# Attention scores with transformed keys, computed on 64 by 64 quarters of the TensorE array into one score buffer

**Profiler page.** One profiled execution on the slowest core, in us unless ns is written; L12 is line 12 of the kernel. 1 busy time (PEld: TensorE's weight loads), 2 busy tenths in 40 slices (PEclk: granted clock), 3 DMA queues, 4 the chain that ended last, 5 costly groups with the idle time before them and its releaser, 6 DMA issues.

```text
span 547.9 us, 13139 instructions
## 1 busy us (share of the span) xinstructions
PE 486.1 (89%) x4145; PEld 360.1 (66%) x4145; DVE 388.1 (71%) x1337; ACT 344.1 (63%) x935; POOL 309.4 (56%) x451
## 2 busy tenths in 40 slices
PE   6999899999999999998989876569898898889985
PEld 5466565666566565665656423269888798789985
DVE  5698988768998979989989995525645556553422
ACT  2656766887877867768755541136666657664664
POOL 5143347555468687786785852564445545554455
PEclk8999999999999999999999977865999979985898
DMA  9928000000000000000000002121221111221110
GB/s 236 175 61 192 2 1 0 2 2 1 2 2 16 16 17 17 15 17 16 16 18 26 25 31 55 45 62 45 57 55 44 41 39 44 60 55 39 49 41 2
DMA packets 36172, 22.47 MB, mean 41 GB/s; under 512 B 13648, under 2 KB 33855, under 8 KB 36104
## 3 DMA queue, kind: packets, MB, share of 16 engines
q1 hardware_dynamic: 30264, 14.70, 12.0%
q0 software_dynamic: 4960, 6.45, 3.9%
q10 hardware_dynamic: 880, 0.48, 0.5%
HBM read 13.07 MB, written 9.27 MB: 41 GB/s over the span
## 4 chain that ended last, share of the span: by engine, by line
PE 54%; DVE 23%; issue 9%; POOL 6%; ACT 3%; another core or an unknown queue 3%; DMA 1%; POOLq 0%; DVEq 0%; ACTq 0%
PE bank L1651 19%; PE bank L1637 8%; PE bank L1588 5%; PE bank L1485 5%; DVE mx L1168 3%; PE bank L1577 3%; PE bank L1506 3%; PE bank L1556 3%; DVE sm L1176 2%; PE bank L1412 2%; POOL rows_hbm L620 2%; POOL pn L644 2%; DVE bd L1190 2%; DVE topi L961 2%
## 5 line engine op out<-in xcount | busy, mean ns | idle before, releaser
L644 POOL TENSOR_TENSOR pn<-pe_,rs 128x256 f32<-128x256 f32 x128 | 78.1, 631 | 101.5 <-DVE rs L1179 93.4
L664 POOL DMA_INDIRECT out<-bt,zs x63 | 62.2, 988 | 61.5 <-DVE bt L1308 45.0
L1305 DVE SCALAR_TENSOR_TENSOR bt<-bank,zs 128x64 f32<-128x64 f32 x91 | 25.6, 281 | 82.0 <-PE bank L1651 64.2
L620 POOL DMA_INDIRECT rows_hbm<-rowb,posu x64 | 65.0, 1015 | 31.2 <-issue 17.2
L1485 PE MATMUL bank<-bd,aa 128*64 128x128 f32 x1024 | 70.0, 279 | 0.6 <-ACT aa L780 0.6
L1485 PEld LDWEIGHTS bank<-bd,aa 128*64 128x64 f32 x1024 | 54.8, 136 | 19.3 <-issue 15.8
L787 ACT ACTIVATE pe_<-sc 128x512 f32<-128x512 f32 x64 | 40.6, 634 | 42.4 <-DVE sc L1171 42.3
L1588 PE MATMUL bank<-pt,bt 128*128 128x256 f32 x256 | 65.9, 380 | 0.3 <-ACT zs L800 0.3
L1168 DVE TENSOR_REDUCE mx<-bank 128x8 f32<-128x512 f32 x64 | 43.8, 684 | 16.6 <-PE bank L1485 16.0
L1588 PEld LDWEIGHTS bank<-pt,bt 128*128 128x128 f32 x256 | 43.6, 190 | 3.8 <-issue 0.5
L864 ACT ACTIVATE aa<-bank,wrec 128x128 f32<-128x128 f32 x112 | 34.7, 401 | 17.8 <-PE bank L1637 15.6
(11 more groups left out here) (299 smaller groups left out, 1148.1 us busy)
## 6 DMA issues: line engine op xcount, KB each, us to landing
zs<-rows_hbm SPq DMA_DIRECT2D x91, 66.0 KB
wloc<-in_L_conv_w_local SPq DMA_DIRECT2D x2, 1152.0 KB, 8.9
rows_hbm<-zrow SPq DMA_DIRECT2D x1, 1914.0 KB, 15.0
x_sb<-in_x SPq DMA_DIRECT2D x3, 512.0 KB, 10.7
wloc<-in_L_ffn_W SPq DMA_DIRECT2D x2, 512.0 KB, 6.6
rows_hbm<-rowb,posu POOLq DMA_INDIRECT x64
out<-bt,zs POOLq DMA_INDIRECT x63
wrec<-in_w2b SPq DMA_DIRECT2D x1, 520.0 KB, 4.1
```

What stands on the lines that cost most here:

```text
L620: nc.gpsimd.indirect_dma_start(out=rows_hbm, out_offset=bass.IndirectOffsetOnAxis(ap=posu[:, t:t + 1], axis=0), in_=rowb[:, t], in_offset= ...
L644: ins = nc.gpsimd.tensor_tensor(pn[:, v % 2, :].rearrange("p (a y k c) -> p a k y c", a=PAIRS, k=2, c=WSZ)[:, :, k], pe_[:, v % 2].rearran ...
L664: nc.gpsimd.indirect_dma_start(out=out, out_offset=bass.IndirectOffsetOnAxis(ap=idx_j, axis=0), in_=ob[:, j % LANES], in_offset=None, boun ...
```

**Old kernel.**

- time, median of 3 runs: 485.87 us (484.5 to 489.73)
- span of the profiled execution, on its page: 547.9 us, mean granted TensorE clock 0.929
- TensorE matmul (PE) busy: 486.1 us, 89% of the span
- VectorE (DVE) busy: 388.1 us, 71%
- ScalarE (ACT) busy: 344.1 us, 63%
- GpSimd (POOL) busy: 309.4 us, 56%
- chain that ended last: PE 54%, DVE 23%, issue 9%, POOL 6%

**Computes.**

```python
q, k, v = _conv(x, w_q), _conv(x, w_k), _conv(x, w_v)        # 1x1 convolutions, 64 -> 8 heads x 32
qw, kw, vw = (to_windows(q, DK), to_windows(k, DK), to_windows(v, DV))
dots = jnp.einsum('bhid,bhjd->bhij', qw, kw) * SCALE          # 64 x 64 per window and head
attn = jax.nn.softmax(dots, axis=-1)
out = jnp.einsum('bhij,bhjd->bhid', attn, vw)
```

**Modification.** G is transposed: the weights are handed in so that the keys are transformed and the raw tokens `xq` serve as queries. `xq` takes the storage of `bd` but holds the tokens twice, on partitions 0 to 63 and 64 to 127, with no zero blocks; one copy of 128 partitions replaces two of 64, and the clearing of `bd` at the start goes away. Per tile, eight products (128 rows contracted, 64 columns held, 128 columns moved) become four on 64 by 64 quarters of the array: quarter (k, w) holds the 64 tokens of window w and moves the transformed keys of four heads, 256 columns, from partition half k. Both PSUM banks together (`dd`) now hold the scores of one tile, heads of the two halves in one bank each, so the dots of a tile wait until the subtraction of the tile just before has been done.

```diff
@@ -275,6 +275,7 @@
         zf = zs[:].rearrange("p b t a c -> p (b t a c)")
+        xq = bd[:, :, :, 0]
         xr = zf[:, 0:SLOTS * ROW].rearrange("p (s r) -> p s r", s=SLOTS)
@@ -289,7 +290,8 @@
 
-        banks = [ctx.enter_context(nc.psum_tensor(f"bank{i}", [P, 512], F32)) for i in range(8)]
+        dd = ctx.enter_context(nc.psum_tensor("dd", [P, 2, 512], F32))
+        banks = [dd[:, i] for i in range(2)] + [ctx.enter_context(nc.psum_tensor(f"bank{i}", [P, 512], F32)) for i in range(2, 8)]
 
@@ -400,7 +402,7 @@
 
-        dots = [banks[0], banks[1]]
+        dots = dd[:, :, 0:2 * P]
         ptb, zb = banks[2], banks[3]
@@ -516,7 +518,6 @@
             nc.gpsimd.memset(xsp[:], 0.0).then_inc(zeroed, 1)
-            nc.gpsimd.memset(bd[:], 0.0).then_inc(zeroed, 1)
             nc.gpsimd.memset(half_pow[:], -0.5).then_inc(rows_set, 1)
@@ -641,10 +642,11 @@
                         for k in range(2):
+                            heads = slice(k * PAIRS, (k + 1) * PAIRS)
                             ins = nc.gpsimd.tensor_tensor(
                                 pn[:, v % 2, :].rearrange("p (a y k c) -> p a k y c", a=PAIRS, k=2, c=WSZ)[:, :, k],
-                                pe_[:, v % 2].rearrange("p (a k) (y c) -> p a k y c", k=2, c=WSZ)[:, :, k],
-                                rs[:, v % 2, k::2].unsqueeze(2).unsqueeze(3).broadcast_to([P, PAIRS, WSZ, WSZ]), ALU.mult)
+                                pe_[:, v % 2, heads].rearrange("p a (y c) -> p a y c", c=WSZ),
+                                rs[:, v % 2, heads].unsqueeze(2).unsqueeze(3).broadcast_to([P, PAIRS, WSZ, WSZ]), ALU.mult)
                         ins.then_inc(pn_ready, 1)
@@ -1163,13 +1165,14 @@
                     if real(t):
-                        src = dots[v % 2][:].rearrange("p (h j) -> p h j", h=HEADS)
+                        src = dots.rearrange("p k (a j) -> p k a j", a=PAIRS)
+                        top_v = mx[:, v % 2].rearrange("p (k a) -> p k a", k=2)
                         wait(dve, dots_done, at(t, TG, v + 1))
-                        nc.vector.tensor_reduce(mx[:, v % 2], src, axis=AX.X, op=ALU.max).then_inc(mx_ready, 1)
+                        nc.vector.tensor_reduce(top_v, src, axis=AX.X, op=ALU.max).then_inc(mx_ready, 1)
                         wait(dve, mx_ready, at(t, TG, v + 1))
                         wait(dve, exp_ready, at(t, TG, v - 1))
-                        nc.vector.tensor_tensor(sc[:, v % 2], src, mx[:, v % 2].unsqueeze(2).broadcast_to([P, HEADS, WT]),
-                                                ALU.subtract).then_inc(sub_ready, 1)
+                        nc.vector.tensor_tensor(sc[:, v % 2].rearrange("p (k a) j -> p k a j", k=2), src,
+                                                top_v.unsqueeze(3).broadcast_to([P, 2, PAIRS, WT]), ALU.subtract).then_inc(sub_ready, 1)
                     t, v = tile(g, u - 1)
@@ -1181,13 +1184,10 @@
                         src = turn[XT][:].rearrange("p (t y n c) -> p t y n c", t=TG, y=WSZ, n=2)
-                        dst = bd[:, b].rearrange("p (t n) k (y c) -> p t y n k c", n=2, y=WSZ)
+                        dst = xq[:, b].rearrange("p (t n) (y c) -> p t y n c", n=2, y=WSZ)
                         wait(dve, xt_done, at(nxt, 1, 1))
                         wait(dve, dots_done, at(nxt, TG, -TG))
-                        if is_step(nxt, 0):
-                            dve.wait_ge(zeroed, 2)
-                        for k in range(2):
-                            nc.vector.tensor_copy(dst[k * C:(k + 1) * C, :, :, :, k, :], src[k * C:(k + 1) * C]).then_inc(bd_ready, 1)
+                        nc.vector.tensor_copy(dst, src).then_inc(bd_ready, 1)
                     if u == 2 and real(prv2):
@@ -1207,7 +1207,7 @@
                         dve.wait_ge(cols_ready, 1)
-                        nc.vector.tensor_tensor(ybias[0:C, :], banks[1][0:C, 256:257], cols[0:C, 2:3], ALU.add).then_inc(ybias_ready, 1)
+                        nc.vector.tensor_tensor(ybias[0:C, :], ptb[0:C, 256:257], cols[0:C, 2:3], ALU.add).then_inc(ybias_ready, 1)
                     if u == 0 and real(g):
@@ -1222,7 +1222,7 @@
                         dve.wait_ge(cols_done, 1)
-                        nc.vector.tensor_copy(cols[:], banks[1][:, 0:3]).then_inc(cols_ready, 1)
+                        nc.vector.tensor_copy(cols[:], ptb[:, 0:3]).then_inc(cols_ready, 1)
                     if is_step(g, 0) and u == 3:
@@ -1476,16 +1476,13 @@
                             wait(pe, a_ready, at(t, PAIRS, PAIRS))
-                            wait(pe, bd_ready, at(t, 2, 2))
-                        wait(pe, sub_ready, at(t, TG, v - 1))
-                        if is_step(t, 0) and v == 1:
-                            pe.wait_ge(ybias_ready, 1)
-                        for pr in range(PAIRS):
-                            for w in range(2):
-                                last = nc.tensor.matmul(
-                                    dots[v % 2][w * WT:(w + 1) * WT, pr * P:(pr + 1) * P],
-                                    aa[:, b, pr, w * TG * WT + v * WT:w * TG * WT + (v + 1) * WT],
-                                    bd[:, b, 2 * v + w].rearrange("p a j -> p (a j)"), start=True, stop=True)
+                            wait(pe, bd_ready, at(t, 1, 1))
+                        wait(pe, sub_ready, at(t, TG, v))
+                        for k, w in ((0, 0), (1, 1), (0, 1), (1, 0)):
+                            ch = slice(k * C, (k + 1) * C)
+                            j0 = (w * TG + v) * WT
+                            last = nc.tensor.matmul(dots[w * WT:(w + 1) * WT, k], xq[ch, b, 2 * v + w], aa[ch, b, :, j0:j0 + WT],
+                                                    start=True, stop=True)
                         last.then_inc(dots_done, 1)
@@ -1528,9 +1525,9 @@
                             if real(nxt):
-                                wait(pe, bd_ready, at(nxt, 2, 2))
+                                wait(pe, bd_ready, at(nxt, 1, 1))
                             else:
-                                wait(pe, bd_ready, 2 * NG)
+                                wait(pe, bd_ready, NG)
                                 wait(pe, x1_ready, at(prv2, 2, 0))
@@ -1559,13 +1556,13 @@
                         pe.wait_ge(rows_in, 16 * 3)
-                        nc.tensor.transpose(banks[1][:, 0:3], rows[:], ident[0:3, 0:3]).then_inc(cols_done, 1)
+                        nc.tensor.transpose(ptb[:, 0:3], rows[:], ident[0:3, 0:3]).then_inc(cols_done, 1)
                     if is_step(g, 0):
                         if u == 0:
 
                             pe.wait_ge(cols_ready, 1)
                             for k in range(2):
-                                last = nc.tensor.matmul(banks[1][0:C, 256:257], wo_sb[:, k], cols[:, k:k + 1],
+                                last = nc.tensor.matmul(ptb[0:C, 256:257], wo_sb[:, k], cols[:, k:k + 1],
                                                         start=(k == 0), stop=(k == 1))
@@ -1573,6 +1570,8 @@
                         wait(pe, pt_ready, at(t, TG, v))
+                        if is_step(t, 0) and v == 0:
+                            pe.wait_ge(ybias_ready, 1)
                         for pr in range(PAIRS):
@@ -1677,7 +1676,7 @@
     laid = {'x': np.asarray(inputs['x']).reshape(B * HI * WI, C),
-            'w_qk': np.stack([heads['q'], heads['q'], heads['k']], axis=2), 'w_vh': heads['v'],
+            'w_qk': np.stack([heads['k'], heads['k'], heads['q']], axis=2), 'w_vh': heads['v'],
             'w_v': np.asarray(inputs['L0_conv_w_v'])[0, 0].reshape(C, 2, P).transpose(2, 1, 0)}
```

**Outcome.** Faster: a run takes 3.3% less time than it did.

The kernel takes 471.11 us (median of 4, 470.79 to 471.7) against 487.8 us for the kernel before, measured beside it (484.5 to 491.23). The ratio is 0.9674, 95% interval 0.9611 to 0.9737: about 16 us faster. In three later sets of measurements the median of the kernel before was 484.65 to 486.33 us, and the kernel after with its products in another order had the ratio 0.9712 to it, 14 us; so the gain is 14 to 16 us. The execution whose profile stands ahead of the prediction ran at a lower granted clock (0.929) than most, so the kernel before was profiled once more, and the lines of before in this part come from that trace: 484.96 us, span 483.2 us, clock 0.991. The stretch of 110 to 250 us is at full clock in both of its traces.

What follows compares the result with a forecast made beforehand. TensorE was taken to limit the attention steps. Savings of 36 us on TensorE and 11 us on VectorE were counted as some 1.3 us per group, 20 us over 16 groups: 467 us, range 455 to 489.

Steps and rivals of the forecast that it cites:

- The rival: Score products: quarters sharing columns or partitions run two at a time, about 1.0 us per tile, 495 us; slower given 0.13.
- That TensorE limits the attention steps: Attention steps, 110 to 250 us: TensorE is the limit, busy 134.5 of 140 us, VectorE 121.1.
- The price of the new products: Score products: four quarters abreast, about a quarter of 1.01 ns per column, 0.52 us per tile; 36 us saved over 64 tiles.
- One copy of VectorE less per group: Token copies on VectorE: one copy of 0.69 us saved per group, 11 us in all.
- The single score buffer: Dots wait for the subtraction of the tile just before; bites only where routing work makes VectorE late.
- the needs of the two engines: Attention steps, per group of 18.6 us: TensorE would need 16.3, VectorE 15.4; about 17.2 to 17.4 expected.

**Why the prediction was right, and where its sizes were off.**

The main cause of the gain is that the four 64 by 64 quarters of the array work abreast. The score products cost 42.9 us in the whole kernel after the change and 70.0 us before. With every product put on rows 0 to 63, so that only two quarters work, the same instructions cost 69.2 us and the kernel 488.25 us, as slow as before the change (ratio 1.0028). In the trace of the kernel after, four records start within 20 ns of each other; in that run, two. This agrees with what the Trainium skill states in "TensorEngine Tiling (Array Packing)", section "Tiling Modes": four independent tiles in the 64 by 64 form. The rival, quarters that run two at a time, is thereby out.

That TensorE limits the attention steps was right in the main before the change, where it was busy 134.5 of 140 us; but leaving out one of VectorE's two copies there gained 3.8 us, so VectorE had a share already. Nearly the whole difference of the traces lies in these steps: the stretch of score products shrank from 284.7 to 271.2 us, the span from 483.2 to 469.5 us.

The price of the new products was put at a quarter of the full array's price per column, 0.52 us per tile; they measured 0.67 us. So 0.42 us per tile was saved instead of 0.57: 27 us in all instead of 36. This is the term that was most mis-sized. The prediction counted two rounds of records at the running price of the full array. In the trace the second round starts 267 ns behind the first and lasts 376 ns to its end; with two quarters, where four rounds follow each other, the later ones come 215 or 216 ns apart. So with only two rounds a tile's start and end weigh more, by these numbers; no run changed the number of rounds.

One copy of VectorE less per group, 11 us in all: it was counted as room on VectorE, not as time. Putting the second copy back in the kernel after cost 5 to 6.5 us (477.59 us), and leaving one out of the kernel before gained 3.8 us (ratio 0.9922). It seems to be worth more where the products are short.

The single score buffer was expected to bite only where VectorE is late, and had no term of its own in the sum. TensorE is idle 8.9 us for it in the whole kernel, two thirds of that in front of one slot of four. In the slot ahead of it TensorE has only about 1.8 us of other work (222.46 to 224.27 us in its timeline), less than the 2 to 4.5 us that were reckoned with for most slots. That wait put into the kernel before cost 3.6 us (ratio 1.0074). In the kernel before, then, the copy and the wait nearly cancel, and the products, 15 to 17 us, are the rest.

About 20 us were expected, of 36 us taken from TensorE, and 14 to 16 came, of 27 us. The share that arrives, a little over half, was set between the needs of the two engines by judgement and not worked out, so that it came out so well is in part luck.

Why not all 27: between the first and the last score product TensorE's busy time fell by 24.3 us, and its idle time rose by 10.7 us, from 13.5 to 24.2 us. Of TensorE's idle time in the whole kernel, 8.9 us stand in front of the score products, where VectorE's subtraction ends them (none before), and 8.9 us in front of the transposes of the probabilities, nearly all ended by GpSimd's product (5.2 us before). For 3.4 us near 270 us the granted clock was at 0.5 (1.2 of 2.4 GHz), right after one such wait of 2.5 us for GpSimd; the kernel before has no such stretch in its attention steps. An estimate from 3.4 us at half the rate is 1.7 us at most; one tile's score products there took 1.13 us, against 0.66 us elsewhere in the trace:

```profile
270.85 1.13 PE L1484 MATMUL dd<-aa,bd 64*64 64x256 f32 x8
```

TensorE and VectorE are now equally busy, 127.7 and 126.9 of 140 us. Moving the token products from VectorE to ScalarE took 16 us from VectorE and gained 3.4 us. Moving convolution products ahead of the score products as well took 5.2 us of waiting from TensorE, gave 7.8 us of it to VectorE, and left the time at 468.02 us against 467.96 us. That the two engines' alternation bounds the steps now fits this, but it isn't shown: which link of it to cut was not found, and GpSimd's product, for which TensorE waits 3.7 us longer than before, was left as it is in every run. A second score buffer with four quarters was not tried: both banks hold one tile's scores. So what the single buffer costs after the change is known only as idle time.

VectorE's relief was also smaller than 11 us: its busy time fell by 7.6 us only (390.6 to 383.0, both at a granted clock of 0.99). The copies fell by 11.0 us, but casts of 128 by 16 elements grew by 4.2 us and the token products by 3.2 us. The last section tells of these; it wasn't shown that they cost time by themselves.

**What to carry to other kernels.**

Products that contract 64 rows and hold 64 columns are worth laying out on all four quarters of the array: here that was worth 15 to 17 us of 488, and block-diagonal operands with zeros go away with it. Before counting the saving as time, ask which engine comes next: where VectorE was 87% busy beside TensorE's 96%, 14 to 16 of 27 us arrived. A wait that is shortened on one of two engines that feed each other may just turn up on the other, so look at the idle time of both.

**What the runs showed that was not expected.**

A cast of 128 by 16 elements on VectorE, 218 ns at the median, took up to 1670 ns in the kernel after, and the token product of 128 by 256 up to 2362 ns against a median of 337; the long ones lie beside rows of GpSimd operations. In the kernel before, the longest cast was 274 ns and the longest token product 720 ns: the change shifted the two engines against each other. The shorter products aren't needed for that: in the kernel before with one of VectorE's two copies left out, the longest cast was 1824 ns. Written as a maximum, the cast was no longer held (184 ns at most), but the subtraction of two tiles behind it then took 1.57 us instead of 0.16. The Trainium skill, "SBUF — State Buffer", section "Who interferes with whom", states that copies, casts and products with a scalar on VectorE can contend with GpSimd for a shared port, that an operation of VectorE with both inputs in SBUF contends with a GpSimd operation that reads SBUF, and that a reduction on this chip never contends. The traces agree for the cast (1670 ns), the token product (2362 ns), the subtraction (1573 ns) and the reduction (184 ns).

A single record of the quarter form is not shorter than the others, 406 ns for 256 columns against 384 ns on the full array; the gain is in how many overlap, four at a time here, so that 512 records take 42.9 us.
